# Layer-norm applies moved from VectorE to ScalarE, a third bf16 term moved to GpSimd, and two GpSimd products in another order

## The chip, the core and the metric

The kernel runs on one core of a Trainium2 chip. The core has five engines, each with an instruction queue of its own that is worked through in order: TensorE (PE in the profile; PEld its weight loads), VectorE (DVE), ScalarE (ACT), GpSimd (POOL) and SyncE (SP), which here only issues DMAs. Engines wait for each other by semaphores. The metric is the device time of one launch in microseconds; less is better.

## What is computed

A cross-attention and a feed-forward network, each behind a layer-norm and with a residual. B = 8 batches of S = 256 rows with E = 512 columns; 32 query heads, 8 key/value heads of D = 16; the FFN's inner width is 2048. Activations and weights of the FFN are rounded to a block format (blocks of 32 share an exponent).

```python
def layernorm(x):
    m, v = mean(x), var(x)
    return (x - m) / sqrt(v + 1e-5)

x = x + xattn(layernorm(x), ctx, ctx)           # softmax(q k / 4) v, 4 query heads per k/v head
h = layernorm(x)
gate = q_act(h) @ q_w(w_gate).T
up   = q_act(h) @ q_w(w_up).T
x = x + q_act(silu(gate) * up) @ q_w(w_down).T  # q_act: block maximum -> exponent -> scale, round, clip at 7.5
```

## The kernel before, in words

Everything is one software pipeline, written out by hand. All engines run the same loop `for s in range(FIRST, LAST)`, s from -9 to 89, and each kind of work has a lag: `stage(s, lag)` is the unit that is due in step s. A step of attention is one key/value head of one batch (64 steps); a step of the FFN is a block v of 512 of the 2048 inner columns for a tile t of 128 rows (16 tiles of 4 blocks, 64 steps). Maxima of scores run in steps 0 to 63, exponentials 10 steps behind, layer-norm 2 of a tile (`LAG_LN2` = 20) in every fourth step from 20, the gate and up products of a block in step v + 23 (`LAG_FFN`), its quantisation one step later, its down product two steps later (`LAG_DOWN`). The FFN's weights are quantised in 24 chunks in steps -9 to 17. Layer-norm 1 of a batch runs ahead: statistics at `LAG_STATS` = -14, apply at -13, splitting into bf16 terms at -12 and -11, transposes after that (steps 8b + lag, for the first two batches some steps later).

In the order in which a block v of the FFN passes through the engines:

- TensorE gate (L909), ScalarE tanh (L554), VectorE `gth` = (tanh + 1) * gate (L748); TensorE up (L918), ScalarE `upc` (L560); GpSimd `u` = gth * upc (L482), 512 columns in float32.
- One step later: VectorE `u_max` (block_max, L621, called at L725), `u_exp` (L626), `u_inv` (L631), `u_scale` (L743), small ones of 16 columns; GpSimd `u8` = u * u_inv as fp8 (L427), at the very top of its step; VectorE `u8c` (clip of u8, L753), straight behind gth of the next block; GpSimd `uq` = u8c * u_scale (L487), or VectorE (L765) for v of 40 and more (`UQ_ON_DVE`).
- TensorE transposes uq (L926), ScalarE copies it, TensorE down (L948); with a tile's last block VectorE adds the residual (L787) and SP stores.

Layer-norm 2 of a tile: VectorE bn_stats (L737) and bn_aggr (L758), GpSimd variance + eps (`veps2`, L460) and its power -1/2 (`rstd2`, L463), VectorE apply `y` (L776), then `y_max`, `y_exp`, `y_inv`, `y_scale`; in the next step GpSimd `y8` (L432), VectorE `y8c` (L772), GpSimd `yq` (L492). Layer-norm 1 likewise for two chunks of a batch: L795, L804, L496, L499, apply `qc` by VectorE (L811). Then q and the keys are split into three bf16 terms: ScalarE first term (L598), GpSimd residue `qres` (L456), ScalarE second term (L591), VectorE third term `qs[:, 2]` (L817), each over 2 x 640 columns.

VectorE's step s holds in this order: row maximum 0 of the scores (`row_max`, L645), u_max, head normalisation of attention (L654, L658), u_exp, bn_stats of layer-norm 2, u_inv, u_scale, row maximum 1, gth, u8c, bn_aggr, row maximum 2, y8c, y, row maximum 3, y_max, head normalisation, output add, statistics of layer-norm 1, y_exp, apply of layer-norm 1, third term, y_inv, y_scale. GpSimd's: u8, y8, weight work (L436, L443, L449), qres, veps2 and rstd2, the splitting of the row maxima (L468 to L474, every eighth step), u, uq, yq, veps and rstd, residual add of attention (L506). TensorE writes scores to three PSUM banks in turn (four until step 22), so it waits when row maxima are late.

Of the kernel before, what the change touches and what calls it, by code (L numbers as in the profile page):

```python
# [53 lines left out]
LAG_LN = -13  # L54
# [24 lines left out]
def build(nc, x, ctx, w_gate, w_up, w_down, out):  # L79
    stack = ExitStack()  # L80
    with stack:
        def sb(name, shape, dt):
            return stack.enter_context(nc.sbuf_tensor(name, shape, dt))
# [4 lines left out]
        def sem(name):  # L88
            return stack.enter_context(nc.semaphore(name))
# [310 lines left out]
        def _(pool):  # L400
# [13 lines left out]
            def blocks(t):  # L414
                return t.rearrange("p (n o) -> p n o", o=BLK)

            def spread(t):

                n = t.shape[-1]
                return t.rearrange("p (n o) -> p n o", o=1).broadcast_to([P, n, BLK])  # L420

            for s in range(FIRST, LAST):
                v = stage(s, LAG_FFN + 1)
                if v is not None:
                    pool.wait_ge(u_inved, v + 1)
                    pool.wait_ge(u8c_done, v)
                    gp.tensor_tensor(blocks(u8), blocks(u[v % 2]), spread(u_inv[:, :]), ALU.mult, saturate=False).then_inc(u8_done, 1)  # L427
                t = tile(s, LAG_LN2 + 1)
                if t is not None:
                    pool.wait_ge(y_inved, t + 1)  # L430
# [20 lines left out]
                if b is not None:  # L451
                    pool.wait_ge(q_one, b + 1)
                    if b >= 1:
                        pool.wait_ge(q_two, b)
                        pool.wait_ge(q_three, b)
                    gp.tensor_tensor(qres[:, :, :], qc[:, :, :], qs[:, 0], ALU.subtract).then_inc(q_res, 1)  # L456
                t = tile(s, LAG_LN2)
                if t is not None:
                    pool.wait_ge(l2_aggr, t + 1)
                    gp.tensor_scalar(veps2[:, :], meanvar2[:, 1:2], EPS, None, ALU.add).then_inc(l2_veps, 1)  # L460
                    pool.wait_ge(l2_veps, t + 1)
                    pool.wait_ge(l2_done, t)
# [13 lines left out]
                if v is not None:  # L476
# [4 lines left out]
                        pool.wait_ge(u_maxed, v - 1)  # L481
                    gp.tensor_tensor(u[v % 2], gth, upc, ALU.mult).then_inc(u_done, 1)  # L482
                v = stage(s, LAG_FFN + 1)
                if v is not None and v < UQ_ON_DVE:
                    pool.wait_ge(u8c_done, v + 1)
                    pool.wait_ge(u_transposed, v)
                    gp.tensor_tensor(blocks(uq), blocks(u8c), spread(u_scale[:, :]), ALU.mult).then_inc(uq_done, 1)  # L487
# [6 lines left out]
                if b is not None:  # L494
                    pool.wait_ge(ln_aggr, 2 * (b + 1))
                    gp.tensor_scalar(veps[:, :], meanvar[:, :, 1], EPS, None, ALU.add).then_inc(ln_veps, 1)  # L496
                    pool.wait_ge(ln_veps, b + 1)
                    pool.wait_ge(ln_done, 2 * b)
                    gp.tensor_tensor(rstd[:, :], veps[:, :], neghalf[:, :], ALU.pow).then_inc(ln_rstd, 1)  # L499
                for use in extra_uses(s):  # L500
                    if use and use[0] == "o":
                        i = use[1]
                        b, half, c = i // 4, i // 2 % 2, i % 2
                        pool.wait_ge(abank_read, a_read["o", i])
                        xh = xr[:, b, c, half * 256:half * 256 + 256]
                        gp.tensor_tensor(xh, xh, att[:, c].rearrange("p h d -> p (h d)"), ALU.add).then_inc(x1_done, 1)  # L506

        @block.scalar
        def _(act):
# [29 lines left out]
            for s in range(FIRST, LAST):  # L539
# [22 lines left out]
                if v is not None:  # L562
# [2 lines left out]
                        act.wait_ge(down_done, v - 1)  # L565
                    sc.activation(uT[:, v % 2].rearrange("p c i -> p (c i)"), fbank_bf[:, 0:IB], ACT.Copy).then_inc(fbank_read, 1)  # L566
                exps(s, 2)
                g = stage(s, LAG_PV)
                if g is not None:
                    act.wait_ge(pv_done, g + 1)  # L570
# [20 lines left out]
                    sc.activation(qs[:, 1], qres[:, :, :], ACT.Copy).then_inc(q_two, 1)  # L591
                b = early(s, LAG_LN)
                if b is not None:
                    act.wait_ge(ln_done, 2 * (b + 1))
                    act.wait_ge(ctx_loaded, 16 * (b + 1))
                    if b >= 1:
                        act.wait_ge(q_transposed, 6 * b - 4)
                    sc.activation(qs[:, 0], qc[:, :, :], ACT.Copy).then_inc(q_one, 1)  # L598
                    act.wait_ge(va_one, 1)
                    if b >= 4:  # L600
                        act.wait_ge(pv_done, KV * (b - 3))
                    for c in range(NC):
                        sc.activation(va[:, b % 4, c, :, 0:D], qc[:, c, E:QW].rearrange("p (h d) -> p h d", d=D),
                                      ACT.Copy).then_inc(va_set, 1)
# [8 lines left out]
        def _(dve):  # L613
# [102 lines left out]
            for s in range(FIRST, LAST):  # L716
# [28 lines left out]
                if vg is not None:  # L745
                    dve.wait_ge(th_done, vg + 1)
                    dve.wait_ge(u_done, vg)
                    ve.scalar_tensor_tensor(gth, th, 1.0, gate_ps[:, :], ALU.add, ALU.mult).then_inc(gth_done, 1)  # L748
                v = stage(s, LAG_FFN + 1)
                if v is not None:  # L750
                    dve.wait_ge(u8_done, v + 1)
                    dve.wait_ge(uq_done, v)
                    ve.tensor_scalar(u8c, u8, 7.5 / 64, -7.5 / 64, ALU.min, ALU.max, saturate=False).then_inc(u8c_done, 1)  # L753
                if t is not None:
                    dve.wait_ge(l2_stats, t + 1)
                    dve.wait_ge(l2_veps, t)
# [2 lines left out]
                weights_scale(s)  # L759
                row_max(s, 2)  # L760
                weights_add(s)
                if vb is not None and vb >= UQ_ON_DVE:
                    dve.wait_ge(u8c_done, vb + 1)
                    dve.wait_ge(u_transposed, vb)
                    ve.tensor_tensor(uq.rearrange("p (n o) -> p n o", o=BLK), u8c.rearrange("p (n o) -> p n o", o=BLK),  # L765
                                     u_scale[:, :].rearrange("p (n o) -> p n o", o=1).broadcast_to([P, IB // BLK, BLK]),
                                     ALU.mult).then_inc(uq_done, 1)
                t1 = tile(s, LAG_LN2 + 1)
                if t1 is not None:
                    dve.wait_ge(y8_done, t1 + 1)  # L770
                    dve.wait_ge(yq_done, t1)
                    ve.tensor_scalar(y8c, y8, 7.5 / 64, -7.5 / 64, ALU.min, ALU.max, saturate=False).then_inc(y8c_done, 1)  # L772
                if t is not None:
                    dve.wait_ge(l2_rstd, t + 1)
                    dve.wait_ge(y8_done, t)
                    ve.tensor_scalar(y, xt, meanvar2[:, 0:1], rstd2[:, :], ALU.subtract, ALU.mult).then_inc(l2_done, 1)  # L776
                row_max(s, 3)
                weights_round(s)
                weights_bits(s)
# [19 lines left out]
                if b is not None:  # L799
                    for c in range(NC):  # L800
# [1 line left out]
                        dve.wait_ge(ln_veps, b)  # L802
                        dve.wait_ge(ln_done, 2 * b)
                        ve.bn_aggr(meanvar[:, c], stats[:, c]).then_inc(ln_aggr, 1)  # L804
                b = early(s, LAG_LN)
                if b is not None:
                    dve.wait_ge(ln_rstd, b + 1)
                    dve.wait_ge(q_res, b)
                    dve.wait_ge(q_one, b)
                    for c in range(NC):  # L810
                        ve.tensor_scalar(qc[:, c, 0:E], xr[:, b, c], meanvar[:, c, 0:1], rstd[:, c:c + 1],  # L811
                                         ALU.subtract, ALU.mult).then_inc(ln_done, 1)
                b = early(s, LAG_SPLIT + 1)
                if b is not None:
                    dve.wait_ge(q_two, b + 1)
                    dve.wait_ge(q_transposed, 6 * b)
                    ve.tensor_tensor(qs[:, 2], qres[:, :, :], qs[:, 1], ALU.subtract).then_inc(q_three, 1)  # L817
                if t is not None:
                    dve.wait_ge(y_exped, t + 1)
                    inverse(y_inv[:, :], y_exp[:, :], 4).then_inc(y_inved, 1)  # L820
# [159 lines left out]
```

## Time and profile before

| | us |
|---|---|
| median of 3 runs | 740.37 |
| lowest and highest | 738.26, 740.59 |
| the profiled execution's span | 736.7 |
| VectorE busy in it | 635.4 |
| TensorE busy | 477.7 |
| GpSimd busy | 430.5 |
| ScalarE busy | 407.0 |

A row of the profile names a line of the kernel, engine and operation, output <- inputs, shapes and a count. Tiles inside one big buffer all bear its name, `ffn`; they are told apart by the line. Behind the bar, or in brackets, stands the idle time of the engine ahead of the instruction and who ended it. Durations contain any time for which an instruction, once started, is held up inside.

### The profile page before, as it was taken

How to read it: one execution, taken by the hardware profiler on the slowest of the kernel's cores; microseconds unless marked ns; L12 is line 12 of the kernel's file. 1: busy time of each engine (PE TensorE's matmuls, PEld its weight loads, DVE VectorE, ACT ScalarE, POOL GpSimd, SP SyncE). 2: the span in 40 equal slices, each digit the busy share in tenths (PEclk: the TensorE clock that was granted, in tenths of full speed). 3: DMA queues.
4: the chain of work that ended last, by engine and by line, in shares of the span. 5: the costliest groups of instructions: out<-in, count | busy, mean ns of one | idle time of the engine just before them, and what ended most of it. 6: DMA issues, size and time to landing. Idle time of an engine off the chain costs nothing.

```text
span 736.7 us, 10832 instructions
## 1 busy us (share of the span) xinstructions
PE 477.7 (65%) x3407; PEld 242.5 (33%) x3456; DVE 635.4 (86%) x1115; ACT 407.0 (55%) x689; POOL 430.5 (58%) x388
## 2 busy tenths in 40 slices
PE   0121333232455776888988888999899889876674
PEld 0120222121122433444543444444344344332221
DVE  7999999999788657799899898988988977888885
ACT  1443544532447647657766765776666667652331
POOL 2655644467466513486576776757767665565463
PEclk9999955555566889999999998999999999999997
DMA  4116818463435463561760751544534000000000
GB/s 149 57 57 149 147 51 168 86 93 113 78 90 48 71 85 38 84 82 24 110 99 2 80 113 13 56 96 45 49 50 45 16 21 2 15 16 14 14 2 29
DMA packets 61672, 47.10 MB, mean 64 GB/s; under 512 B 3480, under 2 KB 52376, under 8 KB 61592
## 3 DMA queue, kind: packets, MB, share of 16 engines
q1 hardware_dynamic: 61616, 46.41, 36.5%
q8 instruction: 28, 0.46, 0.3%
q14 instruction: 28, 0.23, 0.1%
HBM read 33.95 MB, written 12.45 MB: 63 GB/s over the span
## 4 chain that ended last, share of the span: by engine, by line
DVE 19%; PE 19%; issue 18%; POOL 15%; ACT 2%; DMA 1%; SPq 1%; POOLq 0%; DVEq 0%; ACTq 0%
DVE nm L645 5%; PE abank L938 4%; POOL ffn L427 4%; PE scores L863 3%; DVE ffn L753 3%; POOL ffn L482 3%; PE down_ps L948 3%; PE scores L845 2%; PE gate_ps L909 2%; PE up_ps L918 2%; POOL xr L506 2%; DVE u_max L621 1%; DMA kT<-q_scratch 1%; POOL qres L456 1%; DVE ffn L776 1%
## 5 line engine op out<-in xcount | busy, mean ns | idle before, releaser
L645 DVE TENSOR_REDUCE nm<-scores 128x2 f32<-128x512 f32 x220 | 149.0, 681 | 47.4 <-PE scores L845 47.4
L522 ACT ACTIVATE pt<-scores 128x512 f32<-128x512 f32 x256 | 151.2, 598 | 62.9 <-PE scores L863 61.2
L863 PE MATMUL scores<-qT,kT 99*128 99x512 bf16 x256 | 103.6, 407 | 58.6 <-ACT pt L522 28.9
L427 POOL TENSOR_TENSOR ffn<-ffn,u_inv 128x512 fp8e4<-128x512 f32 x64 | 67.1, 1048 | 118.5 <-DVE u_inv L631 118.5
L845 PE MATMUL scores<-kT,qT 96*128 96x256 bf16 x440 | 92.9, 303 | 21.7 <-ACT pt L522 11.2
L482 POOL TENSOR_TENSOR ffn<-ffn 128x512 f32<-128x512 f32 x64 | 85.5, 1336 | 16.6 <-ACT ffn L560 13.3
L436 POOL TENSOR_TENSOR ffn<-ffn,wscale 128x1024 bf16<-128x1024 bf16 x24 | 45.6, 1900 | 62.4 <-DVE ffn L713 62.4
L938 PE MATMUL abank<-pt,va 128*32 128x256 f32 x1024 | 77.2, 424 | 1.6 <-DVE att L658 1.5
L948 PE MATMUL down_ps<-wT,ffn 128*128 128x512 bf16 x237 | 65.6, 395 | 18.3 <-ACT ffn L566 9.0
L909 PE MATMUL gate_ps<-wT,ffn 128*128 128x512 bf16 x242 | 65.0, 386 | 11.9 <-ACT ffn L610 7.1
L753 DVE TENSOR_SCALAR ffn<-ffn 128x512 fp8e4<-128x512 fp8e4 x64 | 58.0, 906 | 12.4 <-POOL ffn L427 12.4
L554 ACT ACTIVATE ffn<-gate_ps 128x512 f32<-128x512 f32 x64 | 38.2, 597 | 52.6 <-PE gate_ps L909 52.6
L443 POOL TENSOR_TENSOR ffn<-xr,winv 128x1024 f32<-128x1024 f32 x24 | 50.5, 2106 | 24.2 <-issue 15.5
L918 PE MATMUL up_ps<-wT,ffn 128*128 128x512 bf16 x240 | 64.0, 386 | 0.8
L845 PEld LDWEIGHTS scores<-kT,qT 96*128 96x128 bf16 x440 | 43.6, 108 | 62.4 <-ACT pt L522 19.3
L876 PE MATMUL abank<-ident,qs 128*128 128x128 bf16 x240 | 26.9, 257 | 46.9 <-ACT qTs L532 46.7
L863 PEld LDWEIGHTS scores<-qT,kT 99*128 99x128 bf16 x256 | 25.7, 100 | 86.8 <-ACT pt L522 32.3
L560 ACT ACTIVATE ffn<-up_ps 128x512 f32<-128x512 f32 x64 | 38.3, 599 | 23.9 <-PE up_ps L918 17.6
L487 POOL TENSOR_TENSOR ffn<-ffn,u_scale 128x512 bf16<-128x512 fp8e4 x40 | 44.4, 1111 | 0.0
L748 DVE SCALAR_TENSOR_TENSOR ffn<-ffn,gate_ps 128x512 f32<-128x512 f32 x64 | 43.4, 678 | 0.0
L621 DVE TENSOR_REDUCE u_max<-ffn 128x16 f32<-128x512 f32 x64 | 43.1, 674 | 0.0
L566 ACT ACTIVATE ffn<-fbank 128x512 bf16<-128x512 bf16 x64 | 38.1, 595 | 9.2 <-PE fbank L926 8.9
(93 smaller groups left out, 1002.1 us busy)
## 6 DMA issues: line engine op xcount, KB each, us to landing
qT<-q_scratch SPq DMA_DIRECT2D x96, 128.0 KB, 5.9
q_scratch<-qTs SPq DMA_DIRECT2D x8, 960.0 KB, 5.7
xr<-in_x SPq DMA_DIRECT2D x8, 512.0 KB, 8.1
xr<-in_L_ffn_w_gate SPq DMA_DIRECT2D x8, 512.0 KB, 3.3
xr<-in_L_ffn_w_up SPq DMA_DIRECT2D x8, 512.0 KB, 3.8
xr<-in_L_ffn_w_down SPq DMA_DIRECT2D x8, 512.0 KB, 3.9
out<-xr SPq DMA_DIRECT2D x16, 256.0 KB, 3.1
kT<-q_scratch SPq DMA_DIRECT2D x48, 64.0 KB, 6.4
```

The source lines that it names most:

```text
L427: gp.tensor_tensor(blocks(u8), blocks(u[v % 2]), spread(u_inv[:, :]), ALU.mult, saturate=False).then_inc(u8_done, 1)
L443: gp.tensor_tensor(blocks(wy[n % 2]), blocks(wnat[n % 2]), spread(winv[n % 2][:, :]), ALU.mult).then_inc(w_norm, 1)
L482: gp.tensor_tensor(u[v % 2], gth, upc, ALU.mult).then_inc(u_done, 1)
L522: sc.activation(pt[g % 2][:, tc, hp * 512:hp * 512 + 512], s_bank["exp", 4 * g + n][:, :], ACT.Exp, scale=float(D) ** -0.5).then_inc(exp_d ...
L645: ve.tensor_reduce(nm[:, b % 2, c, h:h + 2], scores, AX.X, ALU.max, negate=True).then_inc(max_done, 1)
L753: ve.tensor_scalar(u8c, u8, 7.5 / 64, -7.5 / 64, ALU.min, ALU.max, saturate=False).then_inc(u8c_done, 1)
L845: last = te.matmul(s_bank["max", 4 * g + n][:, j * S:j * S + S], qT[b % 2][0:KROWS, G * kv + 2 * hp + j, c * P:c * P + P], kT[b % 3][0:KRO ...
L863: te.matmul(s_bank["exp", 4 * g + n][:, :], kT[b % 3][0:MROWS, kv, tc * P:tc * P + P], qT[b % 2][0:MROWS, h:h + 2, :].rearrange("p h s -> ...
L909: last = te.matmul(gate_ps[:, :], hT[:, t % 2, c, :], wT[:, 0, c * I + col:c * I + col + IB], start=(c == 0), stop=(c == EC - 1))
L918: last = te.matmul(up_ps[:, :], hT[:, t % 2, c, :], wT[:, 1, c * I + col:c * I + col + IB], start=(c == 0), stop=(c == EC - 1))
L938: last = te.matmul(abank[32 * j:32 * j + 32, 0:S], va[:, g // KV % 4, tc, g % KV, :], pt[g % 2][:, tc, j * S:j * S + S], start=(tc == 0), ...
L948: last = te.matmul(down_ps[:, :], uT[:, v % 2, j, :], wT[:, 2, c * E:c * E + E], start=(c == 0), stop=(c == IC - 1))
```

## The change

Three things. The two layer-norm applies go from VectorE to ScalarE, as `Identity(scale * x + bias)` with per-row scale rstd and bias -mean * rstd; GpSimd computes the bias with two more small instructions, behind the power. The third bf16 term of q and k goes from VectorE to GpSimd, with the same waits, behind qres. And GpSimd makes u of block v ahead of u8 of block v - 1, where u8 was at the top of its step; VectorE's u8c moves from straight behind gth to behind row maximum 2. Cut to its core (semaphores' and tiles' declarations left out), in the order GpSimd (`gp`), ScalarE (`sc`), VectorE (`ve`):

```diff
             for s in range(FIRST, LAST):
-                v = stage(s, LAG_FFN + 1)
-                if v is not None:
-                    pool.wait_ge(u_inved, v + 1)
-                    pool.wait_ge(u8c_done, v)
-                    gp.tensor_tensor(blocks(u8), blocks(u[v % 2]), spread(u_inv[:, :]), ALU.mult, saturate=False).then_inc(u8_done, 1)
...
                     gp.tensor_tensor(qres[:, :, :], qc[:, :, :], qs[:, 0], ALU.subtract).then_inc(q_res, 1)
+                b = early(s, LAG_SPLIT + 1)
+                if b is not None:
+                    pool.wait_ge(q_two, b + 1)
+                    pool.wait_ge(q_transposed, 6 * b)
+                    gp.tensor_tensor(qs[:, 2], qres[:, :, :], qs[:, 1], ALU.subtract).then_inc(q_three, 1)
...
                     gp.tensor_tensor(rstd2[:, :], veps2[:, :], neghalf[:, 0:1], ALU.pow).then_inc(l2_rstd, 1)
+                    gp.tensor_scalar(nmean2[:, :], meanvar2[:, 0:1], -1.0, None, ALU.mult).then_inc(l2_nmean, 1)
+                    pool.wait_ge(l2_rstd, t + 1)
+                    pool.wait_ge(l2_nmean, t + 1)
+                    gp.tensor_tensor(mrstd2[:, :], nmean2[:, :], rstd2[:, :], ALU.mult).then_inc(l2_bias, 1)
...
                     gp.tensor_tensor(u[v % 2], gth, upc, ALU.mult).then_inc(u_done, 1)
                 v = stage(s, LAG_FFN + 1)
+                if v is not None:
+                    pool.wait_ge(u_inved, v + 1)
+                    pool.wait_ge(u8c_done, v)
+                    gp.tensor_tensor(blocks(u8), blocks(u[v % 2]), spread(u_inv[:, :]), ALU.mult, saturate=False).then_inc(u8_done, 1)
...
                     gp.tensor_tensor(rstd[:, :], veps[:, :], neghalf[:, :], ALU.pow).then_inc(ln_rstd, 1)
+                    gp.tensor_scalar(nmean[:, :], meanvar[:, :, 0], -1.0, None, ALU.mult).then_inc(ln_nmean, 1)
+                    pool.wait_ge(ln_rstd, b + 1)
+                    pool.wait_ge(ln_nmean, b + 1)
+                    gp.tensor_tensor(mrstd[:, :], nmean[:, :], rstd[:, :], ALU.mult).then_inc(ln_bias, 1)
 ...
                 exps(s, 2)
+                t = tile(s, LAG_LN2)
+                if t is not None:
+                    act.wait_ge(l2_bias, t + 1)
+                    act.wait_ge(y8_done, t)
+                    sc.activation(y, xr[:, t // NC, t % NC], ACT.Identity, bias=mrstd2[:, :],
+                                  scale=rstd2[:, :]).then_inc(l2_done, 1)
...
                 b = early(s, LAG_LN)
                 if b is not None:
+                    act.wait_ge(ln_bias, b + 1)
+                    act.wait_ge(q_res, b)
+                    for c in range(NC):
+                        sc.activation(qc[:, c, 0:E], xr[:, b, c], ACT.Identity, bias=mrstd[:, c:c + 1],
+                                      scale=rstd[:, c:c + 1]).then_inc(ln_done, 1)
 ...
                     ve.scalar_tensor_tensor(gth, th, 1.0, gate_ps[:, :], ALU.add, ALU.mult).then_inc(gth_done, 1)
-                    ve.tensor_scalar(u8c, u8, 7.5 / 64, -7.5 / 64, ALU.min, ALU.max, saturate=False).then_inc(u8c_done, 1)
 ...
                 row_max(s, 2)
                 weights_add(s)
+                if vb is not None:
+                    dve.wait_ge(u8_done, vb + 1)
+                    dve.wait_ge(uq_done, vb)
+                    ve.tensor_scalar(u8c, u8, 7.5 / 64, -7.5 / 64, ALU.min, ALU.max, saturate=False).then_inc(u8c_done, 1)
...
-                if t is not None:
-                    dve.wait_ge(l2_rstd, t + 1)
-                    dve.wait_ge(y8_done, t)
-                    ve.tensor_scalar(y, xt, meanvar2[:, 0:1], rstd2[:, :], ALU.subtract, ALU.mult).then_inc(l2_done, 1)
...
-                        ve.tensor_scalar(qc[:, c, 0:E], xr[:, b, c], meanvar[:, c, 0:1], rstd[:, c:c + 1],
-                                         ALU.subtract, ALU.mult).then_inc(ln_done, 1)
...
-                    ve.tensor_tensor(qs[:, 2], qres[:, :, :], qs[:, 1], ALU.subtract).then_inc(q_three, 1)
```

## Rows read from the trace of the kernel before

**Rows 1.** The page's busy time, share of the span and instructions, by engine.
```profile
PE 477.7 (65%) x3407; PEld 242.5 (33%) x3456; DVE 635.4 (86%) x1115; ACT 407.0 (55%) x689; POOL 430.5 (58%) x388
```

**Rows 2.** Busy time by engine in four stretches, then PE clock, DMA share, GB/s.
```profile
0.00:296.00 296.00, 115.35 (x798) 66.04 (x800) 257.13 (x331) 141.53 (x190) 150.43 (x99) 0.75 0.48 93
296.00:480.00 184.00, 156.72 (x1190) 79.65 (x1211) 163.35 (x338) 122.11 (x231) 125.14 (x128) 0.96 0.47 66
480.00:597.00 117.00, 105.90 (x806) 53.13 (x823) 101.36 (x225) 76.90 (x147) 77.17 (x84) 1.00 0.33 46
597.00:737.00 140.00, 99.69 (x624) 43.73 (x627) 113.51 (x223) 66.43 (x124) 77.79 (x79) 0.94 0.04 15
```

**Rows 3.** Timeline, VectorE and GpSimd, a plain step: start, duration, instruction.
```profile
413.63 0.68 DVE L748 SCALAR_TENSOR_TENSOR ffn<-ffn,gate_ps 128x512 f32<-128x512 f32 x1
414.23 0.42 DVE L753 TENSOR_SCALAR ffn<-ffn 128x512 fp8e4<-128x512 fp8e4 x1
414.39 1.38 POOL L482 TENSOR_TENSOR ffn<-ffn 128x512 f32<-128x512 f32 x1 [0.22 <-DVE ffn L748]
...
416.09 0.69 DVE L645 TENSOR_REDUCE nm<-scores 128x2 f32<-128x512 f32 x1 [0.25 <-PE scores L845]
...
418.46 0.69 DVE L645 TENSOR_REDUCE nm<-scores 128x2 f32<-128x512 f32 x1 [0.60 <-PE scores L845]
419.07 0.68 DVE L748 SCALAR_TENSOR_TENSOR ffn<-ffn,gate_ps 128x512 f32<-128x512 f32 x1
```

**Rows 4.** Groups by line over the whole span: busy us, mean ns, idle before.
```profile
L645 DVE TENSOR_REDUCE nm<-scores 128x2 f32<-128x512 f32 x220 | 149.0, 681 | 47.4 <-PE scores L845 47.4
L427 POOL TENSOR_TENSOR ffn<-ffn,u_inv 128x512 fp8e4<-128x512 f32 x64 | 67.1, 1048 | 118.5 <-DVE u_inv L631 118.5
L753 DVE TENSOR_SCALAR ffn<-ffn 128x512 fp8e4<-128x512 fp8e4 x64 | 58.0, 906 | 12.4 <-POOL ffn L427 12.4
L776 DVE TENSOR_SCALAR ffn<-xr,meanvar,rstd 128x512 f32<-128x512 f32 x16 | 17.1, 1071 | 9.3 <-POOL rstd L463 9.3
L817 DVE TENSOR_TENSOR qs<-qres,qs 128x1280 bf16<-128x1280 f32 x8 | 12.6, 1573 | 0.0
L811 DVE TENSOR_SCALAR qc<-xr,meanvar,rstd 128x512 f32<-128x512 f32 x16 | 10.5, 696 | 0.0
```

**Rows 5.** Timeline: qres on GpSimd and u8c on VectorE at the same time.
```profile
396.14 2.62 POOL L456 TENSOR_TENSOR qres<-qc,qs 128x1280 f32<-128x1280 f32 x1
396.85 2.19 DVE L753 TENSOR_SCALAR ffn<-ffn 128x512 fp8e4<-128x512 fp8e4 x1
```

**Rows 6.** Timeline of VectorE in a plain step of the drain, gth to gth.
```profile
683.31 0.68 DVE L748 SCALAR_TENSOR_TENSOR ffn<-ffn,gate_ps 128x512 f32<-128x512 f32 x1
684.49 1.48 DVE L753 TENSOR_SCALAR ffn<-ffn 128x512 fp8e4<-128x512 fp8e4 x1 [0.49 <-POOL ffn L427]
...
687.69 0.68 DVE L748 SCALAR_TENSOR_TENSOR ffn<-ffn,gate_ps 128x512 f32<-128x512 f32 x1
```

**Rows 7.** ScalarE's group nearest to an apply from SBUF to SBUF.
```profile
L598 ACT ACTIVATE qs<-qc 128x1280 bf16<-128x1280 f32 x8 | 10.2, 1270 | 35.2 <-DVE qc L811 35.2
```

**Rows 8.** Timeline of GpSimd in a tile step that also splits row maxima.
```profile
366.64 0.22 POOL L460 TENSOR_SCALAR veps<-meanvar 128x1 f32<-128x1 f32 x1 [0.65 <-DVE meanvar L758]
366.94 0.57 POOL L463 TENSOR_TENSOR rstd<-veps,neghalf 128x1 f32<-128x1 f32 x1
367.47 0.24 POOL L468 CAST ns<-nm 128x64 bf16<-128x64 f32 x1
...
368.90 1.27 POOL L482 TENSOR_TENSOR ffn<-ffn 128x512 f32<-128x512 f32 x1
```

**Rows 9.** Timeline: gth at both ends of two rounds of eight steps.
```profile
365.45 0.67 DVE L748 SCALAR_TENSOR_TENSOR ffn<-ffn,gate_ps 128x512 f32<-128x512 f32 x1
...
426.69 0.68 DVE L748 SCALAR_TENSOR_TENSOR ffn<-ffn,gate_ps 128x512 f32<-128x512 f32 x1
...
488.05 0.67 DVE L748 SCALAR_TENSOR_TENSOR ffn<-ffn,gate_ps 128x512 f32<-128x512 f32 x1
...
543.06 0.68 DVE L748 SCALAR_TENSOR_TENSOR ffn<-ffn,gate_ps 128x512 f32<-128x512 f32 x1
```

More of the change, by code:

```diff
@@ L109, in build @@
         rstd = sb("rstd", [P, NC], F32)
+        mrstd = sb("mrstd", [P, NC], F32)
+        nmean = sb("nmean", [P, NC], F32)
         nm = sb("nm", [P, 2, NC, H], F32)
@@ L120, in build @@
         rstd2 = sb("rstd2", [P, 1], F32)
+        mrstd2 = sb("mrstd2", [P, 1], F32)
+        nmean2 = sb("nmean2", [P, 1], F32)
         ffn = sb("ffn", [P, 5120], F32)
@@ L196, in build @@
         ln_rstd = sem("ln_rstd")
+        ln_nmean = sem("ln_nmean")
+        ln_bias = sem("ln_bias")
         ln_done = sem("ln_done")
@@ L225, in build @@
         l2_rstd = sem("l2_rstd")
+        l2_nmean = sem("l2_nmean")
+        l2_bias = sem("l2_bias")
         l2_done = sem("l2_done")
@@ L748, in _ @@
                     ve.scalar_tensor_tensor(gth, th, 1.0, gate_ps[:, :], ALU.add, ALU.mult).then_inc(gth_done, 1)
[L749 to L752, printed above, removed]
-                    ve.tensor_scalar(u8c, u8, 7.5 / 64, -7.5 / 64, ALU.min, ALU.max, saturate=False).then_inc(u8c_done, 1)
                 if t is not None:
@@ L804, in _ @@
                         ve.bn_aggr(meanvar[:, c], stats[:, c]).then_inc(ln_aggr, 1)
[L805 to L810, printed above, removed]
-                        ve.tensor_scalar(qc[:, c, 0:E], xr[:, b, c], meanvar[:, c, 0:1], rstd[:, c:c + 1],
-                                         ALU.subtract, ALU.mult).then_inc(ln_done, 1)
[L813 to L816, printed above, removed]
-                    ve.tensor_tensor(qs[:, 2], qres[:, :, :], qs[:, 1], ALU.subtract).then_inc(q_three, 1)
                 if t is not None:
```

## The prediction

> **What bounds the kernel now.** I read the busy line first: VectorE is busy for 86% of the span, TensorE 65%, GpSimd 58%, ScalarE 55% [rows 1]. The stretches then show four stages [rows 2]: up to 296 us (weight quantisation, first batches of attention), 296 to 480 (attention and FFN together, first layer-norm still running), 480 to 597 (the same without it), and 597 to the end (FFN alone, the drain). VectorE is busy 87, 89, 87 and 81% in them, and its queue is in order. So what counts is what stands in VectorE's queue, idle time included.
>
> A plain step of the second stretch, without work for layer-norms [rows 3], runs from one gth product (L748) to the next in 419.07 - 413.63 = 5.44 us. Starts follow each other by 0.60 us for row maxima and gth and by 0.33 us behind u8c (L753). Two waits for scores of TensorE lie in it: 0.25 us (I count 0.33 start to start) and 0.60 us (0.68). Without them VectorE needs 5.44 - 1.01 = 4.43 us. I call that its own work.
>
> The other thing to see is that VectorE and GpSimd hold each other up. u8c takes 0.42 us alone [rows 3] but 906 ns in the mean of 64 [rows 4]. Where GpSimd ran qres (L456, 396.14 to 398.76), u8c, begun at 396.85, took 2.19 us and ended just behind it [rows 5]. In the drain, where GpSimd goes from u8 straight on to u, it takes 1.48 us [rows 6]. Row maxima show no such lengthening.
>
> **The change, part by part.**
>
> *Taken off VectorE.* The apply of layer-norm 2 (17.1 us in 16), of layer-norm 1 (10.5 us in 16) and the third term (12.6 us in 8) [rows 4]: 40.2 us. u8c also no longer meets u: at most 64 x (906 - 420) ns = 31.1 us.
>
> *Put on ScalarE.* 32 applies of 512 columns. The nearest row is 1270 ns for 1280 columns [rows 7]; half of that, 0.64 us, is my value for one, with 0.42 us (VectorE's u8c, as wide) [rows 3] and 1.27 us as its bounds. That is about 20 us on an engine that is 55% busy. It hides beside VectorE's row maxima; if the cover went, it would cost what the apply cost before. I book nothing.
>
> *Put on GpSimd.* Per layer-norm a negated mean and a product. The negated mean is like veps, 0.22 us; the product lies between 0.22 and 0.57 us (the power) [rows 8], with a semaphore's 0.08 us before it. I take 0.22 + 0.08 + 0.2 = 0.5 us. The third term: nearest is qres with the same 1280 columns and inputs of the same types, 2.62 us [rows 5]; bounds 1.57 us (VectorE's mean) and 3.6 us; I take 2.6.
>
> *The new order.* This is what decides. Before, GpSimd makes u8 as soon as u_inv is there, ahead of gth, and u8 is ready when VectorE comes to u8c. Now u (L482) comes first, and it needs gth of the same step. VectorE in turn comes to u8c after gth and only one row maximum. From gth's start: gth ends at 0.68 and u starts at 0.76 (414.39 - 413.63) and takes 1.27 us without u8c beside it [rows 3, 8]; then u8, 1.05 us [rows 4], ready at about 3.05; u8c starts at 3.1. VectorE is free for it at 1.2 (two starts of 0.60). So it waits 1.9 us in every step, and all that is queued behind u8c waits too: the next row maxima, with them TensorE's score banks, u_max, and the next gth. A plain step is then 4.43 + 1.9 = 6.3 us. Where TensorE's lateness set a step's length before, part of the wait covers it; hence 6.3 against 5.44 and not 1.9 more.
>
> *Tile steps (one in four).* GpSimd's chain for layer-norm 2 stands ahead of u: veps at 366.64, the power at 366.94 to 367.51 [rows 8]; with the 0.5 us added it ends 2.2 us behind gth's start, so u starts there and not at 0.76: 1.4 us more for u8c. In one tile step of two the splitting of the row maxima (367.47 to u at 368.90) stands there as well [rows 8], another 1.4 us. Before, none of this held VectorE but for the short wait for rstd.
>
> Eight steps without layer-norm 1 took 543.06 - 488.05 = 55.0 us [rows 9]. Now: 8 x 6.3 = 50.4; VectorE's extra work that stays (4 head normalisations of 0.7, 2 of each of statistics, y_max, output add and y8c at 0.6, 0.6, 0.6 and 0.3, 2 x 0.4 for the exponents of y) 7.8; tile chains 2 x 1.4 and the splitting 1.4, together 4.2; 1.0 for small operations that meet GpSimd. Sum 63.4, or 8.4 more. Eight steps with layer-norm 1 took 426.69 - 365.45 = 61.2 us [rows 9]. Now: 63.4 + 1.4 (statistics) and two new collisions: qres, now free to start earlier, can meet u_inv (0 to 2.6 us, I take 2.1), and the third term on GpSimd stands just where u_exp is due (0 to 2.6, I take 2.3). Sum 69.2, or 8.0 more.
>
> From 296 to 480 us are 184 / 61.2 = 3.0 such rounds: +24. From 480 to 590 us are 110 / 55.0 = 2.0 of the others: +17. In the drain a plain step goes from 687.69 - 683.31 = 4.38 us to 5.3: u8c began at 1.18 and ended at 2.66 [rows 6]; now it begins at 3.1 and ends at 3.5. That is +0.9. Of 23 steps 5 are tile steps with 1.0 more, 5 follow one with 0.4 more, 13 gain 0.6 in the mean since some are bound by TensorE: +15.
>
> *Up to 296 us.* Five batches of layer-norm 1 leave VectorE (5 x 2.5 = 12 us), and five third terms of 2.6 us come to GpSimd, where they shut out VectorE's two-input operations on the weights. From -12 to +6; I take -2.
>
> Sum: -2 + 24 + 17 + 15 = +54 on the span of 736.7 us: 790.7 us. The times' median of 740.37 us lies 3.7 us above that span, so the time is 794 us.
>
> **The rivals.**
>
> *A. GpSimd shuts VectorE out more than I book.* For: GpSimd gets 21 us for third terms and 12 us of small operations, and VectorE's 16-column operations may each stand behind one. If each of 8 batches costs 3 us more and each tile 0.5: 24 + 8 = 32 more, 826 us at the outside; its value 810. Against: many fall where VectorE waits for u8 anyway.
>
> *B. The wait is smaller, as TensorE was the limit.* VectorE's row maxima had 47.4 us of waits for scores in all [rows 4]; if nearly all of them are swallowed by the new wait and the collisions don't occur, the rounds gain 4 instead of 8 (5 x 4 = 20) and the drain 10: 740.4 + 28 = 768.
>
> *C. VectorE's relief wins, the other sign.* It has 40.2 + 31.1 = 71.3 us less to do, 1.1 us per FFN step. If u8 were ready when VectorE comes to it, the time would be near 740.4 - 71 = 669 us at best, some 700 with TensorE's waits. It decides where u and u8 together (2.3 us) end within about 1.1 us more than the row maximum between them and gth, so if u could start 1 us or more before gth ends. GpSimd's queue and gth's semaphore exclude that in all plain steps. The Trainium skill, Perfetto Trace Analysis, "Optimizing Scalar/DVE Operations", advises to offload a saturated VectorE to ScalarE or even GpSimd, and adds that between VectorE and GpSimd it might not help, as they share a port. By its first half this rival would come true; [rows 2] bear out the saturation, [rows 5] the second half.
>
> The Trainium skill, SBUF — State Buffer, the part on engine ports, says that a GpSimd instruction holds the shared ports to its end against VectorE operations in a two-port mode or with two SBUF inputs. By it u_exp waits for the whole third term, which is the upper end above; [rows 5] agree for u8c.
>
> **How the numbers follow.** Forecast 0.70, A 0.15, B 0.08, C 0.05; 0.02 that gains and waits cancel. The forecast alone has -12 to +8 up to 296 us, 0 to 2.6 for each of 6 collisions, and 0.3 us either way in each of 64 steps (19): 768 to 820. About 0.3% is what a measurement of this kernel can tell from no change. Faster 0.05, within 0.3% 0.02, slower 0.93.
>
> **What would show it.** u8c: mean near 0.45 us, but with idle time before it, ended by u8, of 100 us or more in place of 12.4 [rows 4]; GpSimd's wait for u_inv (118.5 us) nearly gone, its new waits are for gth and u8c. Plain steps 6.3 us, drain steps 5.3. The third term on GpSimd near 2.6 us, with a u_exp of over 2 us beside it. ScalarE's applies near 0.65 us with nobody waiting. I am wrong if u8c waits under 1 us per step, or if the stage up to 296 us moves by over 12 us.

## The result and the profile after

The changed kernel takes 796.56 us (794.27 to 798.23) beside 739.92 us for the kernel before in the same session: a ratio of 1.078, 95% interval 1.075 to 1.081. The forecast was 794 us, and its working gives 768 to 820. The profiled execution's span is 792.5 us; before it was 736.7.

The page's span and busy time, kernel after:
```profile
span 792.5 us, 10953 instructions
PE 509.2 (64%) x3456; PEld 251.3 (32%) x3456; DVE 582.4 (73%) x1075; ACT 428.9 (54%) x721; POOL 452.5 (57%) x444
```
VectorE, at 86% before [rows 1], is busy for 73%: it has 53 us less to do and the kernel is 56 us longer. So it waits, and the groups by line of the kernel after say for what (behind the bar: busy us, mean ns; then idle ahead and who ended it):
```profile
L676 DVE TENSOR_REDUCE nm<-scores 128x2 f32<-128x512 f32 x220 | 148.1, 680 | 21.2 <-PE scores L858 20.9
L791 DVE TENSOR_SCALAR ffn<-ffn 128x512 fp8e4<-128x512 fp8e4 x64 | 29.3, 458 | 157.4 <-POOL ffn L499 157.4
L494 POOL TENSOR_TENSOR ffn<-ffn 128x512 f32<-128x512 f32 x64 | 81.2, 1269 | 103.5 <-DVE ffn L779 81.6 <-ACT ffn L580 21.9
L499 POOL TENSOR_TENSOR ffn<-ffn,u_inv 128x512 fp8e4<-128x512 f32 x64 | 67.0, 1048 | 2.3 <-DVE u_inv L662 2.3
L657 DVE TENSOR_SCALAR u_exp<-u_max 128x16 uint32<-128x16 uint32 x64 | 28.5, 445 | 1.7
L464 POOL TENSOR_TENSOR qs<-qres,qs 128x1280 bf16<-128x1280 f32 x8 | 24.3, 3034 | 0.0
L592 ACT ACTIVATE ffn<-xr,mrstd,rstd 128x512 f32<-128x512 f32 x16 | 13.0, 813 | 39.8 <-POOL mrstd L475 39.8
L623 ACT ACTIVATE qc<-xr,mrstd,rstd 128x512 f32<-128x512 f32 x16 | 12.1, 805 | 0.1
L652 DVE TENSOR_REDUCE y_max<-ffn 128x16 f32<-128x512 f32 x16 | 10.8, 676 | 0.5 <-ACT ffn L592 0.5
```
Lines have moved: u8c is L791 (L753 before), u L494, u8 L499, gth L779, u_exp L657, the third term L464. u8c itself fell from 906 to 458 ns [rows 4], 28.7 us in all, but ahead of it VectorE now idles for 157.4 us in place of 12.4: u8 is not there. GpSimd no longer waits for u_inv (2.3 us in place of 118.5); it waits for gth instead. Row maxima wait for scores for 21 us in place of 47: part of the new wait has taken the place of an old one.

A plain step, VectorE and GpSimd, drain of the kernel after (start, duration), to be held against [rows 6]:
```profile
762.23 0.68 DVE L779 SCALAR_TENSOR_TENSOR ffn<-ffn,gate_ps 128x512 f32<-128x512 f32 x1
762.99 1.27 POOL L494 TENSOR_TENSOR ffn<-ffn 128x512 f32<-128x512 f32 x1 [2.94 <-DVE ffn L779]
764.21 1.05 POOL L499 TENSOR_TENSOR ffn<-ffn,u_inv 128x512 fp8e4<-128x512 f32 x1
765.29 0.43 DVE L791 TENSOR_SCALAR ffn<-ffn 128x512 fp8e4<-128x512 fp8e4 x1 [2.39 <-POOL ffn L499]
...
767.45 0.68 DVE L779 SCALAR_TENSOR_TENSOR ffn<-ffn,gate_ps 128x512 f32<-128x512 f32 x1
```
Step: 5.22 us, before 4.38. u starts 0.76 us behind gth's start, u8c 3.06 us behind it. Plain steps with row maxima look alike; the one from 557.95 to 564.22 us takes 6.27, those between 296 and 480 us take 6.4 to 6.5.

The heaviest step, a tile step that also splits row maxima, on the timeline of the kernel after:
```profile
441.28 0.68 DVE L779 SCALAR_TENSOR_TENSOR ffn<-ffn,gate_ps 128x512 f32<-128x512 f32 x1
441.88 0.17 DVE L784 BATCH_NORM_AGGREGATE meanvar<-stats 128x2 f32<-128x6 f32 x1
442.14 0.21 POOL L468 TENSOR_SCALAR veps<-meanvar 128x1 f32<-128x1 f32 x1 [3.62 <-DVE meanvar L784]
443.46 0.19 POOL L475 TENSOR_TENSOR mrstd<-nmean,rstd 128x1 f32<-128x1 f32 x1
...
444.86 1.27 POOL L494 TENSOR_TENSOR ffn<-ffn 128x512 f32<-128x512 f32 x1
446.09 1.05 POOL L499 TENSOR_TENSOR ffn<-ffn,u_inv 128x512 fp8e4<-128x512 f32 x1
...
447.17 0.43 DVE L791 TENSOR_SCALAR ffn<-ffn 128x512 fp8e4<-128x512 fp8e4 x1 [4.54 <-POOL ffn L499]
```
VectorE stands still for 4.54 us while GpSimd works through eight small instructions, u and u8. And the collision with the third term:
```profile
417.23 2.61 POOL L464 TENSOR_TENSOR qs<-qres,qs 128x1280 bf16<-128x1280 f32 x1
...
417.44 2.43 DVE L657 TENSOR_SCALAR u_exp<-u_max 128x16 uint32<-128x16 uint32 x1
419.91 0.17 DVE L662 TENSOR_SCALAR u_inv<-u_exp 128x16 uint32<-128x16 uint32 x1
```
An operation on 16 columns, 0.17 us when alone, ends as the GpSimd instruction ends. Six of 64 u_exp are like this (2.43 to 2.65 us), three beside the third term and three beside qres.

By stretches, measured from gth to gth on both traces: up to the first gth +0.9 us (297.7 beside 296.8), steps 23 to 47 +20.7, 47 to 63 +13.9, 63 to 86 +19.4, the rest +1.0. Together 55.8 us.

### The profile page after: what moved, and what is told of

The parts are those of the page before. It is cut to its first block, busy times and chain, and to the rows that moved or that the text cites. A ratio compares the mean times of both kernels' runs of the same rounds, so it can differ in the third digit from the quotient of the medians.

```text
span 792.5 us, 10953 instructions
## 1 busy us (share of the span) xinstructions
PE 509.2 (64%) x3456; PEld 251.3 (32%) x3456; DVE 582.4 (73%) x1075; ACT 428.9 (54%) x721; POOL 452.5 (57%) x444
## 4 chain that ended last, share of the span: by engine, by line
PE 23%; issue 23%; POOL 17%; DVE 7%; ACT 6%; DMA 1%; POOLq 0%; SPq 0%; ACTq 0%; DVEq 0%
POOL ffn L499 5%; PE up_ps L931 4%; PE abank L951 4%; PE gate_ps L922 4%; PE scores L876 3%; PE down_ps L961 3%; POOL ffn L494 3%; PE scores L858 2%; POOL ffn L503 2%; DVE ffn L791 2%; DVE nm L676 2%; POOL qres L459 1%; ACT ffn L580 1%; ACT pt L542 1%; DMA qT<-q_scratch 1%
## 5 line engine op out<-in xcount | busy, mean ns | idle before, releaser
L676 DVE TENSOR_REDUCE nm<-scores 128x2 f32<-128x512 f32 x220 | 148.1, 680 | 21.2 <-PE scores L858 20.9
L791 DVE TENSOR_SCALAR ffn<-ffn 128x512 fp8e4<-128x512 fp8e4 x64 | 29.3, 458 | 157.4 <-POOL ffn L499 157.4
L876 PE MATMUL scores<-qT,kT 99*128 99x512 bf16 x256 | 107.7, 422 | 53.0 <-ACT pt L542 26.7
L494 POOL TENSOR_TENSOR ffn<-ffn 128x512 f32<-128x512 f32 x64 | 81.2, 1269 | 103.5 <-DVE ffn L779 81.6
L858 PE MATMUL scores<-kT,qT 96*128 96x256 bf16 x440 | 96.1, 311 | 24.8 <-ACT pt L542 16.3
L951 PE MATMUL abank<-pt,va 128*32 128x256 f32 x1024 | 80.4, 438 | 2.7 <-DVE att L689 2.1
L922 PE MATMUL gate_ps<-wT,ffn 128*128 128x512 bf16 x256 | 72.8, 410 | 8.4 <-ACT ffn L641 6.0
L961 PE MATMUL down_ps<-wT,ffn 128*128 128x512 bf16 x256 | 71.5, 405 | 10.2 <-ACT ffn L586 9.3
L931 PE MATMUL up_ps<-wT,ffn 128*128 128x512 bf16 x256 | 72.6, 409 | 0.0
L499 POOL TENSOR_TENSOR ffn<-ffn,u_inv 128x512 fp8e4<-128x512 f32 x64 | 67.0, 1048 | 2.3 <-DVE u_inv L662 2.3
L446 POOL TENSOR_TENSOR ffn<-xr,winv 128x1024 f32<-128x1024 f32 x24 | 51.5, 2146 | 23.9 <-issue 14.9
L876 PEld LDWEIGHTS scores<-qT,kT 99*128 99x128 bf16 x256 | 26.4, 103 | 81.8 <-ACT pt L542 30.0
L586 ACT ACTIVATE ffn<-fbank 128x512 bf16<-128x512 bf16 x64 | 38.0, 593 | 20.8 <-PE fbank L939 20.7
L779 DVE SCALAR_TENSOR_TENSOR ffn<-ffn,gate_ps 128x512 f32<-128x512 f32 x64 | 43.3, 677 | 0.0
```

The source lines that it names most:

```text
L446: gp.tensor_tensor(blocks(wy[n % 2]), blocks(wnat[n % 2]), spread(winv[n % 2][:, :]), ALU.mult).then_inc(w_norm, 1)
L676: ve.tensor_reduce(nm[:, b % 2, c, h:h + 2], scores, AX.X, ALU.max, negate=True).then_inc(max_done, 1)
L858: last = te.matmul(s_bank["max", 4 * g + n][:, j * S:j * S + S], qT[b % 2][0:KROWS, G * kv + 2 * hp + j, c * P:c * P + P], kT[b % 3][0:KRO ...
L876: te.matmul(s_bank["exp", 4 * g + n][:, :], kT[b % 3][0:MROWS, kv, tc * P:tc * P + P], qT[b % 2][0:MROWS, h:h + 2, :].rearrange("p h s -> ...
L922: last = te.matmul(gate_ps[:, :], hT[:, t % 2, c, :], wT[:, 0, c * I + col:c * I + col + IB], start=(c == 0), stop=(c == EC - 1))
L931: last = te.matmul(up_ps[:, :], hT[:, t % 2, c, :], wT[:, 1, c * I + col:c * I + col + IB], start=(c == 0), stop=(c == EC - 1))
```

## The experiments

All medians stand beside the kernel before in the same session (738.4 to 738.5 us); ratios are to that. The changed kernel's 796.56 us, to which some differences below refer, comes from the session of the result, in which the kernel before took 739.92.

**1. The order alone.** The kernel before with GpSimd's u8 moved behind u and VectorE's u8c behind row maximum 2; nothing else.
```diff
 # GpSimd
-                u8 (L427) at the top of the step
...
                 u (L482)
+                u8
 # VectorE
-                u8c behind gth
...
                 row_max(s, 2)
+                u8c
```


> The kernel before with the new order alone (GpSimd's u ahead of u8, VectorE's u8c behind row maximum 2); applies and third term stay on VectorE. Theory (the order makes VectorE wait for u8 in every step): about 805 us, slower than the whole change, since VectorE still has the applies and the third term; idle ahead of u8c above 110 us. Rival A (GpSimd's new work shuts VectorE out and carries the loss): at most 760 us, since no work was moved to GpSimd. Drain steps 5.2 us in place of 4.4 by the theory, 4.4 by the rival.

Measured: 792.83 us, ratio 1.073 (1.068 to 1.079), +54.3 us; rival A falls. The wait ahead of u8c is there, 144.3 of the whole change's 157.4 us:
```profile
L759 DVE TENSOR_SCALAR ffn<-ffn 128x512 fp8e4<-128x512 fp8e4 x64 | 29.3, 458 | 144.3 <-POOL ffn L482 144.3
L774 DVE TENSOR_SCALAR ffn<-xr,meanvar,rstd 128x512 f32<-128x512 f32 x16 | 8.7, 541 | 0.9 <-POOL rstd L458 0.9
```
Drain steps are 5.22 us. But it is not slower than the whole change, as I had expected (805 us). It is 3.7 us faster, of which the difference between the two sessions makes 1.4, so the applies and the third term bring nothing beside this order. The two traces say where the relief went: in the order alone VectorE spends 32.1 us on them (its apply of layer-norm 2 costs 541 ns now that it meets no u). The whole change takes these off, yet VectorE is busy only 7.4 us less (582.4 beside 589.8), since operations that meet GpSimd's take longer, u_exp above all (28.5 us beside 14.3); and it waits 13.1 us more ahead of u8c.

**2. The order undone.** The changed kernel with u8 at the top of the step and u8c behind gth again (experiment 1 in reverse).

> The changed kernel with the old order put back; applies on ScalarE and third term on GpSimd stay. Theory: faster than before, about 725 us, since 40 us of VectorE's work are gone and some 16 to 20 us come back where u_exp or u_inv meets GpSimd's 2.6 us operations. Rival A: 750 us or more.

Measured: 749.02 us, ratio 1.013 (1.009 to 1.018). So the order costs 796.56 - 749.02 = 47.5 us on top of the other two parts, and these cost 10.5 us together where I had expected a gain of 15. That is a miss, and it called for the next runs.

**3. Both applies alone.** The kernel before with the applies on ScalarE and their bias on GpSimd.
```diff
 # GpSimd, behind each power
+                nmean = -mean; mrstd = nmean * rstd
 # ScalarE
+                y = Identity(rstd2 * x + mrstd2), behind exps(s, 2)
+                qc = Identity(rstd * x + mrstd), at the end of the step
 # VectorE
-                y (L776), qc (L811)
```


> The kernel before with the two applies on ScalarE alone (and their bias on GpSimd). Theory: 720 us; 27.6 us of VectorE's work gone, of which some 20 lie where VectorE sets the time. Rival A (small operations added to GpSimd's chain ahead of u hold VectorE up): 738 us or more. Each apply near 0.8 us on ScalarE.

Measured: 743.56 us, ratio 1.006 (1.004 to 1.009). 27.6 us of VectorE's work are gone and the kernel is 5 us slower. A tile step of this run (VectorE, and ScalarE's apply):
```profile
484.76 0.17 DVE L785 BATCH_NORM_AGGREGATE meanvar<-stats 128x2 f32<-128x6 f32 x1
486.15 0.69 DVE L672 TENSOR_REDUCE nm<-scores 128x2 f32<-128x512 f32 x1 [0.64 <-PE scores L860]
486.58 0.81 ACT L588 ACTIVATE ffn<-xr,mrstd,rstd 128x512 f32<-128x512 f32 x1 [1.92 <-POOL mrstd L475]
487.42 0.69 DVE L648 TENSOR_REDUCE y_max<-ffn 128x16 f32<-128x512 f32 x1 [0.58 <-ACT ffn L588]
```
From bn_aggr to y_max are 2.66 us by way of GpSimd and ScalarE. Before, with VectorE's own apply in it, this took 2.2 us in some tile steps (366.38 to 368.61, apply 0.55 us) and 3.1 to 3.2 in most others (apply 1.48 us, held up beside u). The mean of 16 is 2.93 us before and 2.98 here, so the chain has not become longer. y_max waits for y, over the span:
```profile
L648 DVE TENSOR_REDUCE y_max<-ffn 128x16 f32<-128x512 f32 x16 | 11.0, 685 | 19.1 <-ACT ffn L588 19.1
```
19.1 us, before 0.2. But before, VectorE's apply (17.1 us) and its wait for rstd (9.3 us) stood in this place [rows 4]. So of the 17.1 us of layer-norm 2's apply only some 7 are gained on VectorE.

ScalarE pays too. Its queue is in order, and the apply waits in it for GpSimd's bias, 39.6 us in 16 tile steps, with exponentials of the scores (L538) behind it:
```profile
L588 ACT ACTIVATE ffn<-xr,mrstd,rstd 128x512 f32<-128x512 f32 x16 | 13.0, 813 | 39.6 <-POOL mrstd L475 39.6
517.35 0.81 ACT L588 ACTIVATE ffn<-xr,mrstd,rstd 128x512 f32<-128x512 f32 x1 [2.07 <-POOL mrstd L475]
518.98 0.39 PE L860 MATMUL scores<-kT,qT 96*128 96x256 bf16 x2 [2.02 <-ACT pt L538]
```
In tile steps 28, 44, 52 and 60 TensorE's scores wait 2.0 to 2.2 us for exponentials; with VectorE's apply (run 9) they wait 0.25 us there.

The loss itself lies mostly in steps where TensorE's clock is lowered. In three steps from 597 to 622 us this run loses 4.7 us. TensorE pauses there (2.05 us ahead of 611.45), and then its four gate and four up matmuls take 1.24 and 1.91 us in place of 1.04; the stretch 590 to 625 us has a granted clock of 0.90, that of the kernel before (the last line) 1.00:
```profile
590.00:625.00 35.00, 29.29 (x203) 14.28 (x204) 21.98 (x51) 21.57 (x42) 19.92 (x24) 0.90 0.04 11
611.45 0.38 PE L878 MATMUL scores<-qT,kT 99*128 99x512 bf16 x1 [2.05 <-issue]
611.67 1.24 PE L924 MATMUL gate_ps<-wT,ffn 128*128 128x512 bf16 x4
...
613.12 1.91 PE L933 MATMUL up_ps<-wT,ffn 128*128 128x512 bf16 x4
...
590.00:625.00 35.00, 30.57 (x236) 15.02 (x238) 27.80 (x60) 24.65 (x50) 21.89 (x26) 1.00 0.04 12
```
From 613 to 615 us the granted clock is 0.50, the lower of the two levels (1.2 in place of 2.4 GHz), and TensorE becomes what VectorE waits for: gth waits 1.43 us for tanh there. The clock also falls in steps 49 and 50 (pause of 1.77 us, then a clock of 0.55 from 496 to 499 us) and 53 and 54 (pause of 2.02 us, 0.50 from 521 to 523). These seven steps take 8.9 us more than before; the whole trace is 6.1 us longer. The pauses and the lower clock come together, so how much of this is the clock alone is open.

**4. The third term alone** (L817 from VectorE to GpSimd, behind qres).

> The kernel before with the third term on GpSimd alone. Theory: about 745 us; 12.6 us leave VectorE, and in each of 8 batches GpSimd's 2.6 to 3.6 us operation shuts out one or two VectorE operations. If the third term is free for VectorE once it is off its queue: 730 us.

Measured: 742.18 us, ratio 1.004 (1.001 to 1.006): 12.6 us off VectorE make the kernel 3.7 us slower. Of this 3.1 us lie ahead of the first gth (299.95 us beside 296.84), where the term takes GpSimd 3.1 to 3.6 us in four of five cases. VectorE is busy for 640.5 us, 5 more than before with 12.6 us less to do: its clips, u_inv and its operations on the weights take longer beside GpSimd.

**5. Only y8 ahead of u8.** The changed kernel has this as a side effect of its order.
```diff
-                u8 (L427)
                 y8 (L432)
+                u8
```


> The kernel before with one swap on GpSimd: y8 of a tile ahead of u8, as in the changed kernel, while u stays behind u8. Theory (VectorE's clips are held up by a GpSimd instruction that is under way): in the step behind a tile step u8c falls from 1.23 to 0.42 us and y8c from 0.88 to 0.42, the step from 6.03 to about 5.4 where TensorE allows; 16 such steps, so 5 to 15 us less, about 730 us. Rival (these steps are bound by TensorE's scores): within 2 us of before.

Measured: 732.42 us, ratio 0.992 (0.990 to 0.994). In the step behind a tile step:
```profile
430.89 1.05 POOL L432 TENSOR_TENSOR ffn<-ffn,u_inv 128x512 fp8e4<-128x512 f32 x1 [0.32 <-DVE u_inv L631]
...
431.40 0.68 DVE L748 SCALAR_TENSOR_TENSOR ffn<-ffn,gate_ps 128x512 f32<-128x512 f32 x1
432.00 0.42 DVE L753 TENSOR_SCALAR ffn<-ffn 128x512 fp8e4<-128x512 fp8e4 x1
...
436.61 0.68 DVE L748 SCALAR_TENSOR_TENSOR ffn<-ffn,gate_ps 128x512 f32<-128x512 f32 x1
```
u8c is back at 0.42 us and the step at 5.21 us, 6.03 before (435.39 to 441.42). y8c stayed at 0.89: it meets u and not y8, which I had not seen.

**6. u8c one place earlier, and one place later (11), in the changed kernel.** They move nothing but where VectorE comes to wait.
```diff
                 bn_aggr of layer-norm 2
+                u8c                       # run 6
                 row_max(s, 2)
-                u8c                       # as changed
                 y8c
                 row_max(s, 3)
+                u8c, uq of the drain      # run 11
```


> The changed kernel with u8c one place earlier on VectorE, behind bn_aggr and ahead of row maximum 2. Theory (VectorE idles until u8 is there, whatever stands behind it): the idle time ahead of u8c grows by 0.6 us in each of the 41 steps with row maxima, 25 us in all, and the time with it, about 820 us. Rival B (the idle time is a wait that TensorE's lateness would have caused anyway): idle time grows, but the time stays within 5 us of the changed kernel's.

> The changed kernel with VectorE's u8c (with uq of the drain) one place later, behind row maximum 3. Third point of a row with the changed kernel (796.6 us) and the run with u8c ahead of row maximum 2 (830.9 us). Theory (idle time ahead of u8c is what the order costs): 0.6 us less in 41 steps, about 772 us, drain steps unchanged at 5.2 us. Rival (other waits of the changed kernel carry the loss): 790 us or more.

Measured: 830.88 us, ratio 1.126 (1.124 to 1.128), with u8c ahead of row maximum 2; 785.85 us, ratio 1.065 (1.061 to 1.068), behind row maximum 3. The waits ahead of u8c, run 6, then run 11:
```profile
DVE ffn L788 <- POOL ffn L499: 187.2, 64, 5.1
```
```profile
DVE ffn L797 <- POOL ffn L499: 99.8, 53, 5.1
DVE nm L676 <- PE scores L858: 48.9, 47, 4.3
```
Earlier costs 34.3 us for 29.8 us more of waiting, so rival B (TensorE would have been late anyway) falls. Later is not symmetrical: 58 us less of waiting ahead of u8c bring 10.7 us, not 25. Row maxima wait for scores for 48.9 us again, as before the change: 28 us of the wait had only covered for these. The other 19 us lie in VectorE's busy time, which rises from 582.4 to 603.9 us:
```profile
PE 504.6 (64%) x3456; PEld 248.9 (32%) x3456; DVE 603.9 (77%) x1075; ACT 428.7 (55%) x721; POOL 453.2 (58%) x444
L792 DVE TENSOR_SCALAR ffn<-ffn 128x512 fp8e4<-128x512 fp8e4 x16 | 14.2, 888 | 0.0
L662 DVE TENSOR_SCALAR u_inv<-u_exp 128x16 uint32<-128x16 uint32 x64 | 16.3, 255 | 1.9 <-DVE u_exp L657 0.3
```
y8c (L792) took 455 ns in the changed kernel and u_inv 170; they do the same work, at other times relative to GpSimd's instructions.

**7 and 8. A short u**, in the changed kernel and in the kernel before: three quarters of u are not made.
```diff
-                    gp.tensor_tensor(u[v % 2], gth, upc, ALU.mult)
+                    w = IB if v < 2 else IB // 4
+                    gp.tensor_tensor(u[v % 2][:, 0:w], gth[:, 0:w], upc[:, 0:w], ALU.mult)
```


> The changed kernel with u (GpSimd, gth times upc) made for 128 of the 512 columns from block 2 on; three quarters of u are left out. Theory (u stands between gth and u8): u falls from 1.27 to about 0.35 us and u8c comes 0.9 us sooner in each of 62 steps; drain steps from 5.2 to 4.4 us, the whole to about 750 us. Rival A (GpSimd's 2.6 us operations and contention carry the loss): at most 15 us less.

> The kernel before with u made for 128 of the 512 columns from block 2 on; three quarters of u are left out. Control for the run on the changed kernel. Theory: u is off VectorE's path in steps with row maxima, so little changes there; in the drain u8c no longer stands behind u for 1.48 us but for about 0.5, so 20 drain steps of up to 0.9 us: about 722 us. Gain well under that of the changed kernel.

Measured: 763.84 us after (32.7 less than the changed kernel), ratio 1.034 (1.033 to 1.036); 720.12 us before (18.3 less), ratio 0.976 (0.974 to 0.977). The wait ahead of u8c falls from 157.4 to 108.1 us; of these 49 us 13 come back as row maxima's waits for scores (33.6 us in place of 20.9). So u is on the path in both, but where differs. By the traces the changed kernel gains 16.6 us in steps 23 to 63 and 13.1 in the drain (steps 63 to 86), the kernel before under 1.5 in steps 23 to 63 and 8.6 in the drain. The traced execution of run 8 took 726.13 us, 6 more than the median, and lost 3.8 us in steps 65, 66 and 78, so its 8.6 us are too few.

**9. The apply of layer-norm 1 alone on ScalarE** (experiment 3 without layer-norm 2's part).

> The kernel before with the apply of layer-norm 1 alone on ScalarE; layer-norm 2's apply stays on VectorE. It splits the run with both applies (743.6 us). Theory (layer-norm 2's apply comes back too late from GpSimd's longer chain and ScalarE, so y_max waits; layer-norm 1's has a step of slack): about 735 us, a little under before. Rival (any apply on ScalarE costs, through ScalarE's queue): 741 us or more.

Measured: 729.77 us, ratio 0.989 (0.985 to 0.992). Against experiment 3 it says that layer-norm 2's apply costs 13.8 us on ScalarE, and layer-norm 1's, which has a step of slack, brings 8.7. By the traces it gains 5.2 us ahead of the first gth and 6.7 in steps 23 to 47, and loses 3.1 in the drain, in steps 78 to 84 at lowered clock. Of the cost of layer-norm 2's apply (14.9 us between the two traces) 4.3 us lie ahead of the first gth and 9.3 in the seven steps of experiment 3 with the lower clock. The tile steps themselves differ by +0.5 us (40, 48, 56) and -0.4 us (44, 52, 60) in turn.

**10. y8 first, and u of a tile step behind y.**
```diff
                     if v >= 2:
                         pool.wait_ge(u8_done, v - 1)
                         pool.wait_ge(u_maxed, v - 1)
+                    if t is not None:
+                        pool.wait_ge(l2_done, t + 1)
```


> The kernel before with y8 ahead of u8 (732.4 us alone), and in tile steps GpSimd's u waits until VectorE's apply y is done, so that y does not stand behind u. Theory (a GpSimd instruction under way holds up VectorE's): y falls from 1.48 to 0.55 us in 13 or so of 16 tile steps, u ends well ahead of u_max in any case: 722 us. Rival (u is then late for u_max): 732 us or more.

Measured: 725.59 us, ratio 0.984 (0.979 to 0.988), 6.8 us under experiment 5. VectorE's apply, this run:
```profile
L778 DVE TENSOR_SCALAR ffn<-xr,meanvar,rstd 128x512 f32<-128x512 f32 x16 | 8.7, 546 | 9.0 <-POOL rstd L463 9.0
```
546 ns, before 1071 [rows 4]: 8.4 us off this group by a wait on GpSimd, for no work moved.

**12. Three together**: y8 ahead of u8, u behind y, layer-norm 1's apply on ScalarE.

> The kernel before with three edits: y8 ahead of u8, u of a tile step behind y, apply of layer-norm 1 on ScalarE; third term, layer-norm 2's apply and the order of u8 and u as before. Theory: about 718 us, the fastest. Rival (the edits pay for the same waits once): no better than the best of the single runs.

Measured: 716.47 us, ratio 0.971 (0.967 to 0.974), faster than both kernels. Its busy line:
```profile
PE 479.1 (67%) x3456; PEld 242.8 (34%) x3456; DVE 616.0 (86%) x1099; ACT 417.2 (58%) x705; POOL 432.5 (61%) x404
```

## Why the prediction was right, point by point

- **The wait for u8.** Right, and shown by runs 1, 6 and 7: u at 0.76 us, u8c at 3.06 to 3.1 us behind gth; plain steps 6.27 to 6.5 us (forecast 6.3), in the drain 5.22 (5.3). Over the span 157.4 us; I had written 100 or more.
- **The tile chain.** Right: u starts 3.58 us behind gth's start in the heaviest step; 0.76 + 1.4 + 1.4 = 3.56 was booked.
- **Collisions.** The price was right (2.43 to 2.65 us), six times up to step 47. The place was half right: I had qres meet u_inv, it met u_exp. With the order alone (run 1) it is u_inv, three times, for 2.1 us as booked.
- **The terms.** Up to 296 us -2, measured +0.9; rounds with layer-norm 1 +24, measured 20.7; without +17, measured 13.9; drain +15, measured 19.4. The total of 54 us beside 55.8 is in part luck: the two rounds' terms are 6.4 us too high, and the drain and the first term 7.3 too low. The drain term was mis-sized: of five tile steps I had said 1.0 us more, they took 1.4 to 1.9 more in four cases and 3.6 in the first, where row maxima are split.
- **The step that failed: what the applies and the third term are worth.** In the sum I counted them as gone from VectorE and booked nothing for ScalarE. With the order they hardly matter (792.8 us with the order alone, 796.6 with all), so this error hardly touched the total. Carried to the kernel without the new order, the same view said 725 us, and 749.0 was measured. For the third term the price is in the operations of VectorE that it holds up (busy 5 us more with 12.6 us less to do, run 4). For layer-norm 2's apply the words "it hides beside VectorE's row maxima", and "with nobody waiting", failed: y_max waits 19.1 us for it, out of 26.4 that VectorE's apply and its wait had taken, and ScalarE stands 39.6 us for the bias, so that TensorE waits 2.0 to 2.2 us for exponentials in four tile steps (run 3). In the changed kernel y_max waits only 0.5 us for y, because VectorE is then waiting for u8.
- **ScalarE's apply.** 0.81 us, not 0.64: the row that I halved is a copy without per-row operands, and the apply has two. The kernel before shows what one adds: 1146 ns with a per-row bias (L546) and 1057 without (L548), both on 1024 columns. The Trainium skill, ScalarE: Activation LUTs, "What ACT_TABLE_LOAD costs", gives 186 ns + 0.833 ns per column + 93 ns for each per-partition operand, from which 799 ns is an estimate; rows L592 and L623 (813, 805) agree. The third term took 3.03 us in the mean, 2.61 from 285 us on.
- **Rivals.** A (more shut-out): not more than booked; the third term alone costs 3.7 us. B falls by run 6, though run 11 shows that 28 us of the wait did cover TensorE's lateness. C falls by the result, and run 2 shows that the relief does not come even with the old order.

Open: how much of experiment 3's loss is the clock and how much the pauses ahead of it, since no run held the clock fixed and none put ScalarE's apply behind the exponentials; and what the 4.3 us ahead of the first gth are.

## What to carry to other kernels

Where two engines pass one value to and fro each step, read for each what its queue holds between the last input and the output; an instruction put ahead there can cost the other engine its whole length at every step (u is 81 us in all, the order cost 54), and relief elsewhere on that engine did not pay for it here. A move to an idle engine paid where the result has slack (layer-norm 1, -8.7 us) and cost where the next engine reads it at once and it waits at the head of the new engine's queue (layer-norm 2, +13.8 us), whatever the busy shares say. Before moving work off VectorE, look for instructions of it that take over twice their shortest duration, and reorder GpSimd so that they don't meet.

## What the runs showed of the hardware

In these traces a clip, an apply or a 16-column mask of VectorE (all of them read SBUF) that starts with a GpSimd instruction of 512 or more columns or while one is under way nearly always ends when that instruction ends or just behind it, even if it is 0.17 us of work beside 2.6 us; row maxima from PSUM kept 0.68 us throughout. The Trainium skill, SBUF — State Buffer, the part on engine ports, describes such a lock on the shared pair, held for the whole instruction; runs 5 and 10 agree, with 0.42 in place of 1.23 us and 546 in place of 1071 ns once the two no longer meet. I had not expected TensorE's clock to take part. In run 3 pauses of TensorE of 1.8 to 2.7 us, ahead of 496.26, 518.98, 602.27 and 611.45 us, are each followed by 2 to 3 us at a granted clock of 0.50 to 0.55, and the steps there take 0.5 to 1.9 us more. Not every pause is: behind one of 1.79 us that ends at 607.77 in the kernel before, the clock stays at 1.00, as it does behind one of 2.01 us at 576.28 in run 3.
